# Gated delta-rule layer with routed experts: 16x16 substitution blocks on GpSimd and a third level of the block inverse on TensorE

### What is the reference?

```python
v = (xf @ W_write.T); gate, beta, decay = ...      # per token and head
rk = xf / norm(xf)                                 # per head
wk = rk shifted by one token
wk_beta = wk * beta; v = v * beta
dec = cumsum(decay within a chunk)
L_mask = exp(where(lower, dec_i - dec_j, -inf))
M = where(strict_lower, (wk_beta @ wk.T) * L_mask, 0)
A = solve_triangular(eye + M, eye, lower=True)     # the inverse of I + M
v = A @ v
wk_cumdecay = A @ (wk_beta * exp(dec))
def step(S, chunk):                                # in order, over the chunks
    attn = where(lower, (rk @ wk.T) * L_mask, 0)
    v_new = v - wk_cumdecay @ S
    o = (rk * exp(dec)) @ S + attn @ v_new
    S = S * exp(dec_last) + (wk * dw).T @ v_new
    return S, o
x = x + (o * gate) @ W_out.T
```

### Which lines change?

Row substitution now stays inside 16x16 blocks: 14 steps instead of 30, for both 16x16 blocks of each 32x32 block in the same instruction. It runs on GpSimd in one piece (`pool_subst`), ahead of the loop for the first group and in chunks 1, 5 and 9 for the others, and GpSimd also clears `cs` and `xs`. A new level (`pe_y16`, `pe_t16`, `dve_t16`) joins pairs of 16x16 blocks to 32x32 by three batches of 8 matmuls and four VectorE operations per chunk. The order of the steps ahead of the loop changes: the masks of chunks 4 and 5 come after the first chunk's inverse, and the statistics of tiles 8 and 9 after the first transpose. `l1`, the exponentials that the Gram matrices are multiplied with, has two buffers, so that ScalarE may write one while VectorE reads the other; to make room, `xn` has 11 buffers instead of 12. In the loop `pe_vnew` stands after the transposes, the two projections stand between the levels of the inverse, and `pe_u2` after the router. The blocks are transposed back one chunk earlier (n % 4 == 2).

```diff
...
@@ -396,6 +403,8 @@
         eng.wait_ge(k.sem.s_xn, n + 1)
         xr = k.xr[n % 3][:, 0:1024]
         g.tensor_scalar(xr, xr, k.opr[:, n:n + 1], k.nm1[:, n:n + 1], ALU.mult, ALU.add).then_inc(k.sem.s_yx, 1)
+        if n % 4 == 1 and n < 12:
+            pool_subst(nc, eng, k, n // 4 + 1)
         pool_casts(nc, eng, k, dr, range(2 * n, min(2 * n + 2, 16)))
 
     eng.wait_ge(k.sem.s_p, 2 * NCH)
@@ -455,14 +464,42 @@
     eng.wait_ge(k.sem.s_xn, n + 1)
     if n > 0:
         eng.wait_ge(k.sem.s_kt, n)
-    nc.gpsimd.tensor_tensor(hv(k.ktk), hv(k.xn[n % 12]), k.nk[:, n * 8:n * 8 + 8][:, :, None].broadcast_to([128, 8, 128]),
+    nc.gpsimd.tensor_tensor(hv(k.ktk), hv(k.xn[n % 11]), k.nk[:, n * 8:n * 8 + 8][:, :, None].broadcast_to([128, 8, 128]),
                             ALU.mult).then_inc(k.sem.s_ktk, 1)
 
 
 def pool_kdw(nc, eng, k, n):
     if n >= 2:
         eng.wait_ge(k.sem.s_su, 2 * (n - 1))
-    nc.gpsimd.tensor_tensor(hv(k.kdw[n % 2]), hv(k.xn[n % 12]), sc_kind(k, 0, n), ALU.mult).then_inc(k.sem.s_kdw, 1)
+    nc.gpsimd.tensor_tensor(hv(k.kdw[n % 2]), hv(k.xn[n % 11]), sc_kind(k, 0, n), ALU.mult).then_inc(k.sem.s_kdw, 1)
+
+
+def diag16(a):
+    return a.rearrange("p (a r) -> p a r", a=2)[:, :, 0:512].rearrange("p a (i s) -> p a i s", s=32)[:, :, :, 0:16]
+
+
+def pool_subst(nc, eng, k, g):
+    w = k.wf.rearrange("p (a i j) -> p a i j", a=2, j=16)
+    m = diag16(k.xs)
+    s = 32 * g
+    eng.wait_ge(k.sem.s_dx, g + 1)
+    if g > 0:
+        eng.wait_ge(k.sem.s_wb, g)
+    nc.gpsimd.memset(k.cs, 0.0).then_inc(k.sem.s_dw, 1)
+    nc.gpsimd.tensor_copy(w, m).then_inc(k.sem.s_dw, 1)
+    eng.wait_ge(k.sem.s_dw, s + 2)
+    nc.gpsimd.memset(k.wf.rearrange("p (a x) -> p a x", a=2)[:, :, 0:256:17], 1.0).then_inc(k.sem.s_dw, 1)
+    for j in range(14, 0, -1):
+        r = 15 - j
+        i = s + 3 + 2 * (14 - j)
+        t = k.tmp[:, 0:2 * r * j].rearrange("p (a i c) -> p a i c", a=2, c=j)
+        eng.wait_ge(k.sem.s_dw, i)
+        nc.gpsimd.tensor_tensor(t, w[:, :, j + 1:, j:j + 1].broadcast_to([128, 2, r, j]),
+                                m[:, :, j:j + 1, 0:j].broadcast_to([128, 2, r, j]), ALU.mult).then_inc(k.sem.s_dw, 1)
+        eng.wait_ge(k.sem.s_dw, i + 1)
+        nc.gpsimd.tensor_tensor(w[:, :, j + 1:, 0:j], w[:, :, j + 1:, 0:j], t, ALU.add).then_inc(k.sem.s_dw, 1)
+    eng.wait_ge(k.sem.s_dw, s + 31)
+    nc.gpsimd.memset(k.xs, 0.0).then_inc(k.sem.s_dw, 1)
 
 
 def gather_tokens(nc, eng, k, dr, b, last_token, last_bias):
...
@@ -513,23 +550,25 @@
         pe_e2(nc, eng, k, 0, hh)
     for hh in range(2):
         pe_qb(nc, eng, k, 0, hh)
-    pe_rows(nc, eng, k, 1)
-    pe_e1(nc, eng, k, 4)
-    pe_e1(nc, eng, k, 5)
+    pe_y16(nc, eng, k, 0)
+    pe_t16(nc, eng, k, 0)
     pe_y32(nc, eng, k, 0)
     pe_t1u1(nc, eng, k, 0)
     pe_y64(nc, eng, k, 0)
     pe_ks(nc, eng, k, 0)
     pe_u2(nc, eng, k, 0)
+    pe_rows(nc, eng, k, 1)
+    pe_e1(nc, eng, k, 4)
+    pe_e1(nc, eng, k, 5)
     eng.wait_ge(k.sem.d_wo, 16)
     for n in range(NCH):
         m = n + 1
         more = m < NCH
-        pe_vnew(nc, eng, k, n)
         if n + 10 < NCH:
             pe_xnT(nc, eng, k, n + 10)
         if more:
             pe_kT(nc, eng, k, m)
+        pe_vnew(nc, eng, k, n)
         if n in (2, 6):
             pe_gates(nc, eng, k, n // 4 + 2)
         if more:
@@ -543,22 +582,26 @@
         if more:
             pe_qb(nc, eng, k, m, 0)
             pe_qb(nc, eng, k, m, 1)
-            pe_y32(nc, eng, k, m)
+            pe_y16(nc, eng, k, m)
         if n > 0:
             pe_x2T(nc, eng, k, n - 1, 0)
         if more:
+            pe_t16(nc, eng, k, m)
+        pe_proj(nc, eng, k, n, 0)
+        if more:
+            pe_y32(nc, eng, k, m)
+        pe_proj(nc, eng, k, n, 1)
+        if more:
             pe_t1u1(nc, eng, k, m)
-        pe_proj(nc, eng, k, n, 0)
         if n > 0:
             pe_x2T(nc, eng, k, n - 1, 1)
         if more:
             pe_y64(nc, eng, k, m)
-        pe_proj(nc, eng, k, n, 1)
-        if more:
             pe_ks(nc, eng, k, m)
-            pe_u2(nc, eng, k, m)
         if n > 0:
             pe_router(nc, eng, k, n - 1)
+        if more:
+            pe_u2(nc, eng, k, m)
         if n in (2, 6):
             pe_rows(nc, eng, k, n // 4 + 2)
         for c in e1_chunks(n):
...
@@ -745,19 +788,46 @@
     k.clear[6 + hh] = (k.sem.s_x2, 2 * n + hh + 1)
 
 
-def pe_y32(nc, eng, k, n):
+def pe_y16(nc, eng, k, n):
     eng.wait_ge(k.sem.s_ins, n + 1)
     pe_clear(eng, k, W3)
+    m, t = hv(k.mnT[n % 6]), k.tb[n % 2].rearrange("p (h q s) -> p h q s", h=8, q=4)
+    for h in range(H):
+        mm = nc.tensor.matmul(k.pk[W3][:, h * 64:(h + 1) * 64].rearrange("p (q s) -> p q s", q=4), m[:, h, :], t[:, h, :, 0:16], start=True, stop=True)
+    mm.then_inc(k.sem.s_y16, 1)
+    k.clear[W3] = (k.sem.s_y16v, n + 1)
+
+
+def pe_t16(nc, eng, k, n):
+    eng.wait_ge(k.sem.s_y16v, n + 1)
+    eng.wait_ge(k.sem.s_inu, n + 1)
+    u, y = hv(k.ub[n % 2]), k.y16.rearrange("p (h q s) -> p h q s", h=8, q=4)
+    pe_clear(eng, k, B)
+    for h in range(H):
+        mm = nc.tensor.matmul(k.pk[B][:, h * 64:(h + 1) * 64].rearrange("p (q s) -> p q s", q=4), u[:, h, :], y[:, h, :, 0:16], start=True, stop=True)
+    mm.then_inc(k.sem.s_t16, 1)
+    k.clear[B] = (k.sem.s_t16v, n + 1)
+    pe_clear(eng, k, W3)
+    u4 = k.ub[n % 2].rearrange("p (h q s) -> p h q s", h=8, q=4)
+    for h in range(H):
+        mm = nc.tensor.matmul(k.pk[W3][:, h * 64:(h + 1) * 64].rearrange("p (q s) -> p q s", q=4), hv(k.y16)[:, h, :], u4[:, h, :, 16:32], start=True, stop=True)
+    mm.then_inc(k.sem.s_u16, 1)
+    k.clear[W3] = (k.sem.s_u16v, n + 1)
+
+
+def pe_y32(nc, eng, k, n):
+    eng.wait_ge(k.sem.s_t16v, n + 1)
+    pe_clear(eng, k, A)
     m, t = hv(k.mnT[n % 6]), k.tb[n % 2].rearrange("p (h a b) -> p h a b", h=8, b=64)
     for h in range(H):
-        mm = nc.tensor.matmul(k.pk[W3][:, h * 64:(h + 1) * 64].rearrange("p (a b) -> p a b", b=32), m[:, h, :], t[:, h, :, 0:32], start=True, stop=True)
+        mm = nc.tensor.matmul(k.pk[A][:, h * 64:(h + 1) * 64].rearrange("p (a b) -> p a b", b=32), m[:, h, :], t[:, h, :, 0:32], start=True, stop=True)
     mm.then_inc(k.sem.s_y32, 1)
-    k.clear[W3] = (k.sem.s_y32v, n + 1)
+    k.clear[A] = (k.sem.s_y32v, n + 1)
 
 
 def pe_t1u1(nc, eng, k, n):
     eng.wait_ge(k.sem.s_y32v, n + 1)
-    eng.wait_ge(k.sem.s_inu, n + 1)
+    eng.wait_ge(k.sem.s_u16v, n + 1)
     u, y = hv(k.ub[n % 2]), hv(k.y32)
     pe_clear(eng, k, B)
     for h in range(H):
@@ -893,14 +963,13 @@
     dve_xnT(nc, eng, k, 6)
     dve_rows(nc, eng, k, 0)
     dve_xnT(nc, eng, k, 7)
-    dve_stats(nc, eng, k, 8)
     for c in range(4):
         dve_mn(nc, eng, k, c)
         dve_strips(nc, eng, k, c)
     eng.wait_ge(k.sem.s_cs, 1)
     v.tensor_copy(k.cs_sb, pk[7][:, 0:4]).then_inc(k.sem.s_csv, 1)
     dve_transpose_in(nc, eng, k, 0)
-    dve_subst(nc, eng, k, 0, 30, 1)
+    dve_stats(nc, eng, k, 8)
     dve_moments(nc, eng, k, 8)
     dve_xnT(nc, eng, k, 8)
     dve_gates(nc, eng, k, 1)
@@ -909,20 +978,20 @@
     dve_logsig(nc, eng, k, 1)
     dve_moments(nc, eng, k, 10)
     dve_decay(nc, eng, k, 1)
+    dve_transpose_out(nc, eng, k, 0)
     dve_attn(nc, eng, k, 0, 0)
     dve_attn(nc, eng, k, 0, 1)
     dve_query(nc, eng, k, 0, 0)
     dve_query(nc, eng, k, 0, 1)
-    dve_rows(nc, eng, k, 1)
-    dve_mn(nc, eng, k, 4)
-    dve_mn(nc, eng, k, 5)
-    dve_transpose_out(nc, eng, k, 0)
-    dve_strips(nc, eng, k, 4)
-    dve_strips(nc, eng, k, 5)
+    dve_t16(nc, eng, k, 0)
     dve_y32(nc, eng, k, 0)
     dve_t1(nc, eng, k, 0)
     dve_y64(nc, eng, k, 0)
     dve_rhs(nc, eng, k, 0)
+    dve_rows(nc, eng, k, 1)
+    for c in range(4, 6):
+        dve_mn(nc, eng, k, c)
+        dve_strips(nc, eng, k, c)
     for n in range(NCH):
         m = n + 1
         more = m < NCH
...
@@ -944,17 +1013,16 @@
         if more:
             dve_query(nc, eng, k, m, 0)
             dve_query(nc, eng, k, m, 1)
-            dve_y32(nc, eng, k, m)
-            dve_t1(nc, eng, k, m)
+            dve_t16(nc, eng, k, m)
         if n > 0:
             dve_row_scale(nc, eng, k, n - 1)
-        if n % 4 in (1, 2) and n < 12:
-            dve_subst(nc, eng, k, n // 4 + 1, *((25, 21), (12, 8))[n % 4 - 1])
-        if more:
+        dve_x2(nc, eng, k, n, 0)
+        if more:
+            dve_y32(nc, eng, k, m)
+        dve_x2(nc, eng, k, n, 1)
+        if more:
+            dve_t1(nc, eng, k, m)
             dve_y64(nc, eng, k, m)
-        dve_x2(nc, eng, k, n, 0)
-        dve_x2(nc, eng, k, n, 1)
-        if more:
             dve_rhs(nc, eng, k, m)
         dve_row_stats(nc, eng, k, n)
         if n in (2, 6):
...
@@ -1117,37 +1183,15 @@
 
 def dve_transpose_in(nc, eng, k, g):
     eng.drain()
-    nc.vector.transpose(k.xs, k.cs).then_inc(k.sem.s_dx, 1)
-
-
-def dve_subst(nc, eng, k, g, hi, lo):
-    w = k.wf.rearrange("p (i j) -> p i j", j=32)
-    m = k.xs.rearrange("p (i j) -> p i j", j=32)
-    if hi == 30:
-        eng.drain()
```

(114 more changed lines are left out.)

2 lines of the change are left out of this document (1 added, 1 removed).

### What did one profiled run look like?

The page is one execution under the profiler, slowest core; times in us unless marked ns, Lnnn a source line. Parts: engine busy times, 40 slices in busy tenths (PEclk is TensorE's granted clock), DMA queues, the critical chain, the costliest instruction groups (busy, mean ns, idle before and its releaser), DMA issues.

```text
span 1414.4 us, 22080 instructions; the slowest of 8 cores (1393.1 to 1414.4 us)
## 1 busy us (share of the span) xinstructions
PE 1045.9 (74%) x7804; PEld 701.9 (50%) x7804; DVE 492.3 (35%) x1140; ACT 482.6 (34%) x940; POOL 372.4 (26%) x352
## 2 busy tenths in 40 slices
PE   1415645567676776876099989898989989898995
PEld 0303423344454444544075656566575656566572
DVE  5675466856874676444301010110101010110100
ACT  2203533266445544562040413223140413223140
POOL 3101222203321221220234232324233232323200
PEclk9966777779868977997599999999999999999998
DMA  5605465436764001107471996599321998101000
GB/s 123 120 1 104 47 89 86 72 67 90 108 96 66 31 31 36 55 31 205 162 243 44 226 209 145 124 187 215 99 48 37 201 201 162 47 1 46 1 3 0
DMA packets 49656, 136.59 MB, mean 97 GB/s; under 512 B 23008, under 2 KB 23952, under 8 KB 41360
## 3 DMA queue, kind: packets, MB, share of 16 engines
q0 software_dynamic: 39472, 94.28, 37.1%
q1 hardware_dynamic: 10080, 40.91, 9.1%
HBM read 427.80 MB, written 36.72 MB: 328 GB/s over the span
## 4 chain that ended last, share of the span: by engine, by line
PE 58%; DVE 17%; ACT 8%; issue 7%; DVEq 3%; DMA 3%; another core or an unknown queue 2%; ACTq 1%; POOL 0%; SPq 0%; POOLq 0%
PE pq L841 23%; PE pq L857 21%; PE pq L743 5%; DVE arena L1139 3%; DVE arena L1137 3%; DMA x2d<-arena 2%; ACT arena L1517 2%; DVE arena L993 1%; ACT arena L1521 1%; DVE arena L1106 1%; DVE arena L1114 1%; DVE arena L1165 1%; ACT arena L1493 1%; PE pq L810 1%
## 5 line engine op out<-in xcount | busy, mean ns | idle before, releaser
L841 PE MATMUL pq<-arena 128*128 128x256 bf16 x2816 | 335.2, 284 | 45.4 <-issue 22.6
L841 PEld LDWEIGHTS pq<-arena 128*128 128x128 bf16 x2816 | 284.6, 102 | 96.6 <-issue 51.1
L1443 ACT ACTIVATE arena<-pq,arena 128x256 bf16<-128x256 f32 x352 | 165.6, 474 | 462.1 <-PE pq L841 413.1
L857 PE MATMUL pq<-arena 128*128 128x512 bf16 x1408 | 309.0, 379 | 0.0
L857 PEld LDWEIGHTS pq<-arena 128*128 128x128 bf16 x1408 | 136.9, 98 | 159.0
L1344 DVE COPY arena<-pq 128x1024 bf16<-128x1024 bf16 x22 | 15.2, 692 | 522.9 <-PE pq L870 522.9
L432 POOL DMA_INDIRECT arena<-we2t,widx_u x80 | 79.1, 989 | 206.1 <-PE pq L857 206.1
L424 POOL DMA_INDIRECT arena<-we1t,widx_u x80 | 79.7, 996 | 196.1 <-PE pq L841 170.2
L458 POOL TENSOR_TENSOR arena<-arena 128x1024 bf16<-128x1024 bf16 x16 | 31.4, 1962 | 291.2 <-PE pq L676 275.2
L743 PE MATMUL pq<-arena 128*128 128x512 bf16 x256 | 79.0, 464 | 0.1
L983 DVE TENSOR_TENSOR arena<-pq,arena 128x512 f32<-128x512 f32 x44 | 27.3, 683 | 127.1 <-PE pq L857 127.1
(11 more groups left out here) (208 smaller groups left out, 1370.5 us busy)
## 6 DMA issues: line engine op xcount, KB each, us to landing
arena<-x SPq DMA_DIRECT2D x29, 512.0 KB, 4.0
x2d<-arena SPq DMA_DIRECT2D x16, 513.0 KB, 7.5
w1b<-we1t POOLq DMA_DIRECT2D x16, 512.0 KB, 14.7
w2b<-we2t POOLq DMA_DIRECT2D x16, 512.0 KB, 15.0
arena<-w1b SPq DMA_DIRECT2D x8, 1024.0 KB, 18.8
arena<-w2b SPq DMA_DIRECT2D x8, 1024.0 KB, 8.2
arena<-wwT POOLq DMA_DIRECT2D x1, 2048.0 KB, 21.6
arena<-woT POOLq DMA_DIRECT2D x1, 2048.0 KB, 18.0
```

The costliest lines, as they stand in the source:

```text
L841: mm = nc.tensor.matmul(pk[i % 3][:, 0:256], k.w1(c)[:, kc, fi * 128:(fi + 1) * 128], k.xhT(b % 2)[:, kc, :], start=(kc == 0), stop=(kc == ...
L857: mm = nc.tensor.matmul(pk[4 + u * 2 + jh][:, 0:512], k.h1(c * 4 + fs)[:, u * 128:(u + 1) * 128], k.w2(c)[:, fs, jh * 512:(jh + 1) * 512], ...
L1443: s.activation(k.h1(f), k.pk[(b * 32 + f) % 3][:, 0:256], AF.Relu, bias=k.be1g(b % 2)[:, f:f + 1]).then_inc(k.sem.s_relu, 1)
```

### How long did it take before?

| what | value |
|---|---|
| median of 3 runs | 1421.05 us (1420.39 to 1445.03) |
| the profiled execution | 1416.31 us, its slowest core spans 1414.4 us |
| spans of the 8 cores | 1393.1 to 1414.4 us |
| PE busy | 1045.9 us (74%) |
| DVE busy | 492.3 us (35%) |
| ACT busy | 482.6 us (34%) |
| POOL busy | 372.4 us (26%) |
| 0 to 695 us (chunks and routing) | PE 397.4, DVE 424.8, ACT 291.7, POOL 147.6 us busy |
| 695 to 1414 us (experts) | PE 648.5 us busy |

### What did the forecast say?

The bound was one chunk-by-chunk chain across engines, none full, with VectorE's 32x32 row substitution in its middle. Terms -27 - 52 - 6 + 22 = -63 us gave 1358 us from 1421, range 1336 to 1386.

### What happened to the run time?

The kernel now needs 4.7% less time.

The changed kernel takes 0.9532 of the time of the kernel before, 95% interval 0.9488 to 0.9576, so 1354 us where the kernel before has 1420.7 (1420.7 x 0.9532). Forecast were 1358 us.

What follows compares the result with a forecast made beforehand.

Steps and rivals of the forecast that it cites:

- Ahead of the loop, -27 us: Before the first chunk: the first group's 26 us of substitution leave the path, moved masks give some 3, less the new level.
- In the loop, -52 us for three groups: Chunks 8 to 10: substitution holds 2.5, 4.8 and 10.2 us, so 17.5 a group and 52 for three go.
- The second buffer of mask products, -6 us: In the loop: the second buffer of mask products takes about 6 us off.
- GpSimd's piece, 12 to 18 us and beside the other work: On GpSimd: 28 small steps with the clears take an estimated 12 to 18 us and fit beside other work.
- The new level, +22 us: Each chunk: projections hide the middle; the inverse's last strip and ScalarE's inserts come 1 to 2 us later, 16 x 1.4.
- the moved masks: Ahead of the loop: masks of chunks 4 and 5 behind the first inverse give some 3 us, less the new level.
- The forecast's way to the other side: Whole kernel: an unhidden ladder and GpSimd's delays give 1421 - 85 + 80 + 15 = 1431 us.
- the longer ladder of matmul, eviction, matmul: Each chunk, in the other-side case: the ladder isn't hidden at all and costs 5 us a chunk.
- GpSimd hold three chunks up by 5 us each: Other-side case: GpSimd's substitution holds the state decay and the inserts back by 5 us in three chunks.

### Why was the prediction right in its time and wrong in its terms for level and order?

In this section the first output is the first matmul of chunk 0's output, which ends the part ahead of the loop, and the first expert matmul ends the whole stage before the experts.

**The total.** Forecast were 1358 us, within 1336 to 1386. Measured is a ratio of 0.9532 (0.9488 to 0.9576) to the kernel before, 1354 us. The main cause is the row substitution leaving VectorE's path: with its steps left out of the kernel before, the first expert matmul comes 81.8 us earlier (625.7 instead of 707.5 us), and the changed kernel has it 69.9 us earlier. That the total came so close was luck, as the sum below shows.

**Ahead of the loop, -27 us.** The reading was that a stretch of 27 us in which TensorE does nothing and VectorE is busy 21.3 us goes away, since GpSimd substitutes while VectorE goes on. The first output starts at 134.6 us instead of 162.8, 28.2 us earlier. Right: 24 us of it come where the steps alone are left out of the kernel before.

**In the loop, -52 us for three groups.** It was worked out from the excess of chunks 9 and 10 over chunk 11, the one without substitution, as 17.5 us for this group of chunks, times three. Without the steps the loop from first to last output takes 428.0 us instead of 485.5, so they held 57 us there. The total is near, but the reading behind it was only partly right. This group gets 14.8 us shorter without its steps, and the two before it 19.0 and 21.4. Chunk 10's excess of 10.2 us held 6.0 of substitution; the rest stays when the steps are gone (28.9 us for chunk 10, 24.4 for chunk 11), and what makes it was not told apart. So one group was put too high, and it stood for two that hold more.

**The second buffer of mask products, -6 us.** With one buffer in the changed kernel the first expert matmul comes 6.8 us later. The size matches, but as a net: chunk 1 got 6.5 us shorter in that run, because a slow meeting of GpSimd and VectorE did not take place. Without this the buffer would have been worth an estimated 13 us.

**GpSimd's piece, 12 to 18 us and beside the other work.** It takes 16.4 us. The forecast named the 1.98 us of a 1024-element product as its source, which by elements alone gives only 4.3 us for 2,240 elements; the rest of its estimate it did not work out. In the trace a step takes 0.23 to 0.42 us, where nothing holds it up, and the 28 of a group 9.8 us; gaps, copy and clears are the rest. That it fits beside the other work was only nearly so: without the steps the first expert matmul comes 11.9 us earlier. Of these, 5.6 us are in chunk 1, where a state decay that GpSimd starts right behind its piece holds up VectorE's two query products (the next chunk's queries times exponentials), so that they take 3.6 us instead of 1.3. Back on VectorE the same steps take only 12.4 us a group and cost 39.9 us in all. So of the substitution's 82 us the smaller blocks are worth an estimated 30 and the other engine 40.

**The new level, +22 us.** This step failed in its size. The forecast said that the two projections hide the middle of the level and that only the last strip comes 1 to 2 us later in each chunk. Without the level the first expert matmul comes 49.7 us earlier, 3.1 us a chunk. The forecast looked at the end of the level, and most of the cost is at its start, ahead of the projections: TensorE runs in order, its second batch waits for VectorE to evict the first product, and in VectorE's order that eviction stands behind two query products of 0.7 us and VectorE's own wait for their exponentials. The wait sums to 30.4 us over 15 chunks. With the eviction put ahead of the queries, and nothing else changed, it falls to 2.0 us and the first expert matmul comes 35.0 us earlier. So 35 of the level's 50 us are that wait and what hangs on it, a lower granted clock with it: in the loop of one core it was 0.86 with the wait and 0.90 without, and the same 3165 matmuls kept TensorE busy for 327.6 and 311.8 us.

**The new order of the steps, not priced.** The forecast gave the order in the loop no term, and ahead of it it gave the moved masks 3 us. Without the level, but with GpSimd's steps, the changed kernel is 37.8 us ahead of the kernel before without substitution. The kernel before already had that wait of TensorE for an eviction behind the query products, 29.1 us in 15 chunks, only for the first product of the 32x32 level. Putting that eviction ahead of the queries there gives 35.1 us, so the wait alone can be worth nearly all of the 38. The change got rid of it by placing a projection between that product and its use: in the changed kernel without the level TensorE waits 2.5 us in all for that eviction. The earlier transpose back gives 2.1 us at most: chunks 3, 7 and 11 got shorter by it and chunks 2, 6 and 10 longer.

**The sum.** From the kernel before: -81.8 for the substitution, -37.8 for order and buffer, +49.7 for the level make -69.9. These are three steps along one path of kernels, so they add up by themselves; on another path each may have another size. GpSimd's exposed 11.9 us are within the -37.8, so order and buffer may be worth up to 50; that was not told apart. Forecast for the three were -79, -6 and +22, in all -63. The total came out close because two misses of opposite sign, 32 us too little gain and 28 us too little cost, cancelled. They are two sides of one thing: the wait that the order removed was brought in again by the level.

**The forecast's way to the other side** had the longer ladder of matmul, eviction, matmul cost 5 us a chunk and GpSimd hold three chunks up by 5 us each. The ladder costs 3.1 us, and GpSimd's hold is felt mostly in one chunk (5.6 us).

### What carries over to other kernels?

Before pricing new work, walk the order of each engine's program at the place where it goes: a short eviction costs what stands ahead of it in its engine's order, that engine's own waits included, if TensorE waits for it, and not its own 0.8 us. Look in the waits of the kernel before for a wait of that kind, since a change may move it rather than add it; here one line of order was worth 35 us, half as much as the whole change. And do not take the excess of one chunk over the next for the price of what differs in the code: it gave 10.2 us where 6.0 were found, and the chunks that shrank by 19 us between the kernels had mostly passed a wait on to their neighbours (2 us in the total). Nor is a piece's cost its length: a shift of some 2 us decided whether two engines met, and with it about 6 us.

### What did the runs show of the hardware?

VectorE and GpSimd hold each other up. In the kernel before, core 2, two substitution steps of much the same size as the one ahead of them take five times as long. First VectorE, then GpSimd, in the same microseconds (start, length):

```profile
227.45 0.40 DVE L1139 TENSOR_TENSOR arena<-arena 128x228 f32<-128x228 f32 x1
227.92 2.01 DVE L1137 TENSOR_TENSOR arena<-arena 128x234 f32<-128x234 f32 x1
230.00 1.94 DVE L1139 TENSOR_TENSOR arena<-arena 128x234 f32<-128x234 f32 x1
232.02 1.25 DVE L1137 TENSOR_TENSOR arena<-arena 128x238 f32<-128x238 f32 x1
```

```profile
227.78 1.90 POOL L458 TENSOR_TENSOR arena<-arena 128x1024 bf16<-128x1024 bf16 x1 [14.79 <-PE pq L676]
229.63 2.06 POOL L465 TENSOR_TENSOR arena<-arena 128x1024 bf16<-128x1024 bf16 x1
231.68 1.34 POOL L398 TENSOR_SCALAR arena<-arena,opr,nm 128x1024 f32<-128x1024 f32 x1
```

Each step ends 0.2 to 0.3 us after the GpSimd instruction that was running ends, where it should take 0.40 us. 21 of the 240 steps on that core are long in this way, and together they take 25.6 us more than the shortest step of the same shape, a quarter of the steps' busy time: the 0.46 us mean that the forecast read held a wait. In the changed kernel copies of the masks within SBUF (0.37 us) and query products (0.69 us) are caught in the same way, up to 2.00 and 2.97 us; the products that read one input from PSUM were not, their longest is 0.69 us. GpSimd is held up too: where its small steps meet query products, as at 317.6 us, they take 0.63 us instead of 0.37. The Trainium skill, "SBUF — State Buffer", section "Who interferes with whom", says that a VectorE instruction with two SBUF inputs contends with a GpSimd instruction that reads SBUF, and that the port pair they share is an exclusive lock. The trace agrees for VectorE's steps, with 2.01 for 0.40 us.

For small steps GpSimd is not far behind VectorE: 28 elements take 0.23 to 0.26 us there and 0.19 us on VectorE, 112 elements 0.38 to 0.42 and 0.28 us.
